# GpSimd sums the two channel halves ahead of a LayerNorm's ones-matmuls

## The diff under test

The norm gets a GpSimd step. It adds the two halves of X of block q into sum_x, and the two halves of the squares of block q-1 into sum_sq, both double buffered. TensorE's mean and variance become one matmul each, on these sums. TensorE waits for GpSimd's semaphores (both, sqs) instead of the inputs and ScalarE's squares, and ScalarE frees its buffer of squares by sqs instead of var. In the combine GpSimd takes the place LAG - 1, and the other three engines take their norm steps one group later than before. The first norm's block and the experts' block get GpSimd's loop. Everything else is the same.

```diff
--- before.py
+++ after.py
@@ -79,6 +79,9 @@
     body(NT // 2 - 1)
 
 
+SPACE = 11
+
+
 class Norm:
 
 
@@ -91,11 +94,13 @@
         self.NB = 2 * BATCH if tok else 6
         self.W = TOK // self.NB
         self.IN = SIDE if tok else P
-        self.sem = {k: new(f"{L}_{k}") for k in ("mean", "cent", "sq", "var", "ln", "rstd", "norm")}
+        self.sem = {k: new(f"{L}_{k}") for k in ("both", "mean", "cent", "sq", "sqs", "var", "ln", "rstd", "norm")}
         if space is None:
-            space = ctx.enter_context(nc.sbuf_tensor(f"{L}_space", [P, 7 * self.W], F32))[:]
+            space = ctx.enter_context(nc.sbuf_tensor(f"{L}_space", [P, SPACE * self.W], F32))[:]
         self.sq = space[:, 0:4 * self.W].rearrange("p (b i w) -> p b i w", b=2, i=2)
         self.rs = space[:, 4 * self.W:7 * self.W].rearrange("p (b w) -> p b w", b=3)
+        self.sum_x = space[:, 7 * self.W:9 * self.W].rearrange("p (b w) -> p b w", b=2)
+        self.sum_sq = space[:, 9 * self.W:11 * self.W].rearrange("p (b w) -> p b w", b=2)
         self.steps = self.NB + 2
 
     def block_of(self, q):
@@ -123,18 +128,27 @@
         nc, sem, W, ones = self.nc, self.sem, self.W, self.m["ones_c"]
         if q < self.NB:
             wait(pe, sem["cent"], q - 1)
-            self.ready(pe, q)
-            for i in range(2):
-                mm = nc.tensor.matmul(self.mean_ps(q), ones[:], self.m["X"][:, i, q * W:(q + 1) * W],
-                                      start=(i == 0), stop=(i == 1))
-            mm.then_inc(sem["mean"], 1)
+            pe.wait_ge(sem["both"], q + 1)
+            nc.tensor.matmul(self.mean_ps(q), ones[:], self.sum_x[:, q % 2, :], start=True, stop=True).then_inc(sem["mean"], 1)
         if 0 < q <= self.NB:
             b = q - 1
-            pe.wait_ge(sem["sq"], 2 * b + 2)
+            pe.wait_ge(sem["sqs"], b + 1)
             wait(pe, sem["ln"], b - 1)
-            for i in range(2):
-                mm = nc.tensor.matmul(self.var_ps(b), ones[:], self.sq[:, b % 2, i, :], start=(i == 0), stop=(i == 1))
-            mm.then_inc(sem["var"], 1)
+            nc.tensor.matmul(self.var_ps(b), ones[:], self.sum_sq[:, b % 2, :], start=True, stop=True).then_inc(sem["var"], 1)
+
+    def gpsimd(self, pool, q):
+        nc, sem, W, X = self.nc, self.sem, self.W, self.m["X"]
+        if q < self.NB:
+            self.ready(pool, q)
+            wait(pool, sem["mean"], q - 1)
+            nc.gpsimd.tensor_tensor(self.sum_x[:, q % 2, :], X[:, 0, q * W:(q + 1) * W], X[:, 1, q * W:(q + 1) * W], ALU.add
+                                    ).then_inc(sem["both"], 1)
+        if 0 < q <= self.NB:
+            b = q - 1
+            pool.wait_ge(sem["sq"], 2 * b + 2)
+            wait(pool, sem["var"], b - 1)
+            nc.gpsimd.tensor_tensor(self.sum_sq[:, b % 2, :], self.sq[:, b % 2, 0, :], self.sq[:, b % 2, 1, :], ALU.add
+                                    ).then_inc(sem["sqs"], 1)
 
     def vector_heads(self, dve):
         if self.tok:
@@ -161,7 +175,7 @@
         nc, sem, rs = self.nc, self.sem, self.rs
         if q < self.NB:
             act.wait_ge(sem["cent"], q + 1)
-            wait(act, sem["var"], q - 1)
+            wait(act, sem["sqs"], q - 1)
             for i in range(2):
                 nc.scalar.activation(self.rows(self.sq[:, q % 2, i, :]), self.block_of(q)[:, i], ACT.Square
                                      ).then_inc(sem["sq"], 1)
@@ -209,6 +223,11 @@
             nc.scalar.preload_act_table_set(EXP_LN)
             for q in range(norm.steps):
                 norm.scalar(act, q)
+
+        @block.gpsimd
+        def _(pool):
+            for q in range(norm.steps):
+                norm.gpsimd(pool, q)
 
 
 def softplus_heads(nc, act, sem, s, ps, bias, k):
@@ -1090,7 +1109,7 @@
 GOT = (1, 1) + (2,) * ((NQ - 2) // 2)
 SENT = (6, 6, 4, 2)
 LAG = 2
-LATE_P, LATE_D, LATE_A = LAG - 1, LAG, LAG + 1
+LATE_G, LATE_P, LATE_D, LATE_A = LAG - 1, LAG, LAG + 1, LAG + 2
 
 
 class Combine:
@@ -1110,7 +1129,7 @@
         if then:
             eps, tok, self.loads = then
             self.norm = Norm(nc, m, f"{L}n", ctx, new, eps, 4, lambda eng, q: self.added(eng, self.groups(q)), tok,
-                             space[:, 2 * NQ * D:2 * NQ * D + 7 * (TOK // (2 * BATCH))])
+                             space[:, 2 * NQ * D:2 * NQ * D + SPACE * (TOK // (2 * BATCH))])
         self.every = 3 if then else 2
 
     def on_act(self, q):
@@ -1192,6 +1211,11 @@
         if self.norm:
             self.norm.vector_heads(dve)
 
+    def gpsimd(self, pool):
+        for g in range(NQ + LAG):
+            for n in self.after(g, LATE_G):
+                self.norm.gpsimd(pool, n)
+
     def tensor(self, pe):
         nc, sem, ident = self.nc, self.sem, self.m["ident"]
         for g in range(NQ + LAG):
@@ -1306,6 +1330,7 @@
                 store(k, k % 2)
             for s, count in stored:
                 pool.wait_ge(s, count)
+            combine.gpsimd(pool)
 
         @block.tensor
         def _(pe):
```

## What the kernel has to compute

```python
def _ln_c(v, eps=1e-06):
    m = jnp.mean(v, axis=1, keepdims=True)
    s = jnp.var(v, axis=1, keepdims=True)
    return (v - m) / jnp.sqrt(s + eps)

x = x + _L0_conv_ref(_ln_c(x), ...)
t = _to_tokens(x)
t = t + _L0_ffn_ref(_ln_t(t), ...)
x = _from_tokens(t, x)
x = x + _L1_conv_ref(_ln_c(x), ...)
...
```

## The kernel as it stood

| | |
|---|---|
| time, median of 3 | 1753.42 us (1751.04 to 1753.86) |
| the profiled execution | 1754.69 us, span of the trace 1752.5 us |
| busy in the span | PE 80%, DVE 68%, POOL 67%, ACT 55% |
| first norm | starts with the first input at 6.36 us, last write of Xn's blocks ends at 28.07 us |
| second norm | first mean at 900.54 us, last write ends at 931.61 us |
| POOL busy 0 to 31.5 us | 0.20 us |
| POOL busy 870 to 935 us | 3.97 us, all of it ahead of the norm |
| granted clock of TensorE | 1.00 from 6 to 28.5 us; 0.97, then 1.00 from 900 to 925 us |

### One profiled run, no edit

The page is one execution under the profiler, slowest core; times in us unless marked ns, Lnnn a source line. Parts: engine busy times, 40 slices in busy tenths (PEclk is TensorE's granted clock), DMA queues, the critical chain, the costliest instruction groups (busy, mean ns, idle before and its releaser), DMA issues. The chain is left out here.

```text
span 1752.5 us, 26915 instructions
## 1 busy us (share of the span) xinstructions
PE 1409.4 (80%) x7982; PEld 977.4 (56%) x7983; DVE 1190.2 (68%) x1145; ACT 955.9 (55%) x1878; POOL 1167.6 (67%) x750
## 2 busy tenths in 40 slices
PE   7677777777753999999976777777777662999997
PEld 5333333333332999999964333333333242999996
DVE  3799999999967222222232999999999956444443
ACT  5788888888833111111145888888888732111112
POOL 0699999999962344444300999999999942455541
PEclk9999999999966999999988999999999875999998
DMA  3876877886839111111143787787787644111115
GB/s 114 183 173 158 176 174 156 177 175 157 176 95 382 36 36 36 36 36 36 27 148 67 172 177 169 161 174 173 158 176 173 145 188 172 40 48 48 45 44 177
DMA packets 73159, 227.57 MB, mean 130 GB/s; under 512 B 12064, under 2 KB 23200, under 8 KB 63648
## 3 DMA queue, kind: packets, MB, share of 16 engines
q1 hardware_dynamic: 63584, 199.81, 46.8%
q0 software_dynamic: 9536, 27.27, 4.8%
HBM read 188.04 MB, written 38.99 MB: 130 GB/s over the span
## 5 line engine op out<-in xcount | busy, mean ns | idle before, releaser
L642 DVE TENSOR_TENSOR_SCAN L_h<-ps,L_h 128x770 f32<-128x770 f32 x384 | 658.1, 1746 | 25.5 <-ACT ps L526 24.8
L713 POOL TENSOR_TENSOR L_h<-L_h,L_cbq 128x1536 f32<-128x1536 f32 x192 | 607.8, 3178 | 11.8 <-DVE L_h L642 11.8
L526 ACT ACTIVATE ps<-L_dwq,L_negA 128x384 f32<-128x384 f32 x768 | 413.1, 573 | 134.1 <-DVE L_h L642 119.1
L723 POOL TENSOR_TENSOR L_h<-L_dwq,L_cbq 128x1152 f32<-128x1152 f32 x96 | 292.3, 3045 | 33.5 <-DMA L_cbq<-cb_rows 33.5
L386 PE MATMUL ps<-L_h,same 128*32 128x384 f32 x1536 | 185.9, 513 | 73.8 <-POOL L_h L713 73.7
L1370 ACT ACTIVATE L0e_hT<-ps 128x512 f32<-128x512 f32 x86 | 51.4, 597 | 266.9 <-PE ps L1336 266.9
L1388 DVE COPY Xn<-L_w 128x2048 f32 x86 | 107.9, 1256 | 121.4 <-PE ps L1336 110.0
L629 DVE TENSOR_TENSOR L_h<-L_dwq,ps 128x1536 f32<-128x1536 f32 x96 | 166.0, 1730 | 16.5 <-DMA L_dwq<-dw_rows 16.5
L1336 PEld LDWEIGHTS ps<-L0e_xT,Xn 128*128 128x128 f32 x1376 | 159.5, 194 | 2.4 <-DVE L0e_xT L1381 1.3
L376 PE MATMUL ps<-L_u,wp 128*128 128x384 f32 x288 | 134.1, 548 | 33.3 <-DVE L_h L629 33.1
L1336 PE MATMUL ps<-L0e_xT,Xn 128*128 128x128 f32 x1376 | 159.8, 278 | 0.9 <-DVE L0e_xT L1381 0.9
(11 more groups left out here) (276 smaller groups left out, 2072.9 us busy)
## 6 DMA issues: line engine op xcount, KB each, us to landing
L_dwq<-dw_rows SPq DMA_DIRECT2D x192, 384.0 KB, 6.3
L_cbq<-cb_rows SPq DMA_DIRECT2D x192, 288.0 KB, 10.8
dw_rows<-L_dw SPq DMA_DIRECT2D x48, 384.0 KB, 2.3
L_w<-in_up SPq DMA_DIRECT2D x16, 1024.0 KB, 12.0
L_w<-in_down SPq DMA_DIRECT2D x8, 1024.0 KB, 32.0
L_w<-results SPq DMA_DIRECT2D x32, 256.0 KB, 5.8
L_w<-in_down SPq DMA_DIRECT2D x8, 512.0 KB, 27.2
tok_rows<-Xn POOLq DMA_DIRECT2D x4, 768.0 KB, 11.9
```

Of the source, the lines that this page charges most:

```text
L526: nc.scalar.activation(da(c), dwq[:, r, c % Q, 0, :], ACT.Exp, scale=negA[:, 0, c:c + 1]).then_inc(sem["da"], 1)
L642: nc.vector.tensor_tensor_scan(h_pair(r, j), da_pair(j), h_pair(r, j), 0.0, ALU.mult, ALU.add).then_inc(sem["scan"], 1)
L713: nc.gpsimd.tensor_tensor(hc[:, Q * k:Q * k + Q, :], driven(r, k), spread(cbq[:, r, k, :]), ALU.mult).then_inc(sem["hc"], 1)
L723: nc.gpsimd.tensor_tensor(driven(r, k)[:, g:Q], dwq[:, r, g:Q, 1, :], cbq[:, r, Q + 3 - k, :].unsqueeze(1).to_broadcast([P, Q - g, T]), AL ...
```

## Timing with the edit

New time over old: 1.0038, so close to no change.

The changed kernel takes 1758.93 us (median of 7 runs, 1755.11 to 1760.96) against 1752.37 us before: ratio 1.0038, 95% interval 1.0026 to 1.0049, or 6.6 us more. The traced execution is the fastest of the seven (1755.11 us), and that of before (1754.69 us) was 2.3 us slower than its median. So the two traces' spans differ by only 0.5 us, and the losses have to be read stage by stage.

The account below looks back on a forecast made before the run. A ring of engines, not one engine's load, was taken to bound both norms. First norm +1.6 us and its tail +0.4, second norm's tail +0.5: +2.5 us on 1753.4, predicting 1755.8 us, range 1752.5 to 1760.0.

Parts of the forecast that it names:

- within 0.2%: Whole kernel: time within 0.2% of the kernel before, chance 0.62; slower had 0.33, faster 0.05.
- the tail of the second norm: End of the second norm: the group of delay moved behind the last arrival leaves a slightly longer tail, +0.5 us.
- fit inside: Second norm: GpSimd's 1.6 us a block fit inside its ring, where successive centrings stand 3.69 us apart.
- The first norm's ring: First norm: two GpSimd adds make two blocks take 4.40 us, +1.6 us over seven blocks, plus +0.4 for the tail.
- The rival in the forecast: GpSimd adds of 1.1 us instead of 0.80 while VectorE streams: 1759 us; slower overall had chance 0.33.
- The way to a faster kernel: TensorE's load is the limit after all: 16 pairs less 0.42 us each give 1747 us; faster had chance 0.05.

## Review

### Why the forecast held in its range and missed in its sum

- **Outcome.** The kernel became 6.6 us slower (ratio 1.0038, 1.0026 to 1.0049). The forecast was 1755.8 us, +2.4, most likely within 0.2%, range 1752.5 to 1760.0. The 1758.93 us measured lie in the range and on the forecast side, but past the 0.2%. That they lie in the range is in part luck: its upper end was set for slow GpSimd adds, which didn't come, and two costs that the forecast hadn't counted filled the room.
Before the change GpSimd's ran from 889.7 to 896.8 us under the combine. With its adds in the second norm it starts at 927.5, ends at 935.5, and holds the barrier that VectorE could have passed at 931.8. The stage from the combine's table load to the next Mamba block grew from 51.49 to 54.48 us. Shown three ways: a second drain ahead of the adds brought the changed kernel from 1.0038 to 1.0015 and the stage to 51.61 us; the same line brought the kernel with only the second norm changed from 1.0046 to 1.0014; and one GpSimd operation of 0.19 us, put late into the kernel before, cost 5.1 us (ratio 1.0029) and made the stage 55.58 us. The worth of the drain is 2.9 to 4.1 us in the traces and 4.0 to 5.6 us between the ratios.
- **The step that failed: the tail of the second norm.** The forecast booked "+0.5" for the norm steps placed one group later, and said that GpSimd's adds "fit inside". They do: centrings stand 3.64 us apart, 3.69 before, and the last scaling comes 0.75 us earlier in its stage. What it left out is that the block's end waits for GpSimd too: the stage with its barrier became 3.0 us longer. The room on GpSimd was read from its busy time, and a drain isn't counted as busy.
- **The first norm's ring: mechanism right.** The forecast put two adds into the ring of two blocks, 4.40 us instead of 3.95. Measured 4.20 at the full clock, with adds of 0.79 and 0.81 us (0.80 estimated). The first norm's last scaling started 1.66 us later in the trace; +2.0 was forecast.
- **A second omitted term: TensorE's clock around the first norm, its cause shown only in part.** Full clock (2.4 GHz) is first recorded at 16.4 to 21.0 us in the three kernels with GpSimd's sums there and half of TensorE's passes gone, and at 9.4 to 14.6 us in the four without the sums; until then TensorE runs at the half clock (1.2 GHz). With only the first norm changed the kernel was +4.2 us (1.0024, 1.0014 to 1.0035). With the removed passes put back as useless matmuls the full clock came at 10.4 us, two passes took 0.65 us instead of 1.17, the norm's end was 1.0 us earlier, and the kernel was +2.1 us (1.0012, 1.0001 to 1.0024); the two intervals overlap. The rise agrees with the Trainium skill, "TensorE: Matmul & The Clock Gate", section "What's actually happening": TensorE's clock is gated by how busy it has been, with an idle state at half the rate.
- **The stretch at half clock behind the norm, its cause open.** Of the 3.7 us by which the Mamba block's 12th table load came later, 1.7 are the norm's and 2.0 lie in the block itself. Between 32 and 36 us, at its start, the granted clock was 0.50 against 0.84. In the eight traces the time from the block's first load to the 12th goes roughly with how long the clock was half in it: 73.8 and 74.0 us with 10.2 us at half clock, 74.5 and 74.6 with 12.5 and 12.6, 75.2 to 76.0 with 13.1 to 17.1. The useless matmuls didn't shorten this time (17.1 us with them, 13.1 without), so no run shows that the missing passes lengthened it.
- **The rival in the forecast fell.** It asked for adds of 1.1 us while VectorE streams. They took 0.81 to 0.88 on average; a single one took 1.33 us and stood beside VectorE's scaling. Its 1759 us came true by other causes. The way to a faster kernel, TensorE's load as the limit and 1747 us, was given little chance and didn't come: TensorE lost 11.1 us of busy time and the kernel lost 6.6.
- **Open.** The parts don't add up. First norm alone +4.2, second alone +8.1, both +6.6 us. By the traces' stages the second norm should cost 3.2, and with the early drain nothing, where +2.5 us (0.4 to 4.7) was measured. Each has about 2 us of interval, and executions differ by as much in stages that the change doesn't touch (routing 42.9 to 45.8 us; the first norm, where it was left alone, 1.4 us longer in the one trace whose full clock came at 14.6 us). No run settles whether more than that is in it.

### What to carry to other kernels

Before giving an idle engine work, look at what it does at the end of its block: its share of busy time shows neither drains nor barriers, and an engine that has issued many indirect DMAs can owe several microseconds that only stay hidden while it finishes early. A drain placed by hand right behind those DMAs takes them where nobody waits: it brought the changed kernel from +0.38% to +0.15%. And work taken from TensorE gives nothing where a ring of handoffs is the limit; it can cost, if the clock then comes up later (about 1 us of the first norm here).

### What the runs showed of the hardware

- GpSimd's first drain after the 86 indirect DMAs of an experts' block took 7.08 to 7.09 us when it began within 0.3 us of the last store's semaphore, and as long (7.10 us beyond the add of 0.19 us) when it began 39 us later. The experts' last block, which has no norm, shows 7.08 us as well. With another drain since the DMAs it took 0.1 us beyond the last add.
- The control records of all eight traces, counted by the DMAs that GpSimd had issued since its last drain: with none a drain ended 0.05 to 0.08 us after the operation that it waited for, with the router's 4 direct ones 0.41 to 0.43 us, with 86 indirect ones 7.08 to 7.11 us. An estimate from the three: 0.08 to 0.09 us a DMA. No run varied the number alone.
- The granted clock that the profile gives for the first microseconds is 1.00, but there is no clock record before 9.4 us (before) or 16.4 us (after), and two passes took 1.17 us there against 0.65 to 0.75 later; one pass falls from 0.69 to 0.41 us where the first record stands. The pass length is the surer reading; the 1.00 from 6 us on that stands in the table of the profile before isn't measured for its first three.
- One more operation on an idle engine can cost 27 times its own length: 0.19 us of GpSimd, 5.1 us of kernel.
